# Context and its weights loaded with two neighbouring features per partition, in a gated cross-attention and feed-forward layer

## The chip, the cores and the metric

The kernel runs on all 8 cores of one Trainium2 chip. Each core computes two of the 16 batches with every weight; no core talks to another. The metric is the device time of the slowest core in microseconds (us), and a measurement is the median of several runs.

## The reference

For each batch: 256 tokens of x, 256 tokens of context, model width 256, 16 heads of 16 columns, causal attention, and then a feed-forward part with eight low-rank experts of which two are chosen per token. Everything is float32.

```
n   = layernorm(x)
q, k, v = n @ wq.T, ctx @ wk.T, ctx @ wv.T          # 16 heads of 16
x   = x + tanh(g_xattn) * (softmax(causal(q k.T / 4)) v) @ wo.T
n   = layernorm(x)
out = x + tanh(g_ffn) * sum over experts e of gate_e *
      (relu(n @ wi.T + bi + (n @ A_e.T) @ B_e.T) @ w2.T + bo)
```

What matters here: the contraction of the key and value projections runs over the 256 context features, and a sum over features has no order of its own. Queries need the layer norm of x; keys and values need only the context.

## The kernel before

The host hands every core its context transposed, `ctxT`, 256 features by 512 tokens (two batches of 256), and all weights transposed, so that features are rows. A 256-row operand is held in SBUF as `[128 partitions, 2, columns]`. In `by_rows` partition p holds rows p and 128 + p, so a load takes two separate runs of memory per partition. The helper `project` multiplies with `i` = 0 and 1 in the middle index and adds both products in PSUM.

Each engine runs a program written out by hand; engines meet through semaphores. Two queues issue the loads. SyncE (SP) issues, in this order, the context of batch 0, x of batch 0, `wq`, x of batch 1, `wo`, two halves of `wi`, `w2` and five small ones. ScalarE (ACT) issues `wk`, `wv`, the context of batch 1, `ab` and `wb` before its first computation. A load of 16 shares raises its semaphore to 16 once all have landed.

TensorE (PE) first runs 16 warm-up products on zeros (line 512), then the list `STEPS`. It starts:

```
("k", 0), ("v", 0, 0), ("xT", 0), ("q", 0), ("v", 0, 1), ("S", 0), ("xT", 1), ("S", 1), ...
```

`("k", 0)` (keys of batch 0) waits for `wk` and the context of batch 0; `("v", 0, 0)` waits for `wv` too; `("xT", 0)` (line 448) transposes the normalised x of batch 0; `("q", 0)` waits for `wq` and for ScalarE's copy of that transpose. The keys of batch 1 stand further on. VectorE (DVE) waits for x of batch 0 and runs its layer norm (lines 700 to 708, with the reciprocal square root on GpSimd, line 931), then the same for batch 1, and then the row maxima of the scores.

Of the kernel before, what the change touches and what calls it, by code (L numbers as in the profile page):

```python
# [14 lines left out]
P = 128  # L15
CORES = 8
ALL_BATCH, SEQ, D = 16, 256, 256
NB = ALL_BATCH // CORES
# [116 lines left out]
def flamingo_layer(nc, x, ctxT, g_xattn, g_ffn, wqT, wkT, wvT, woT, wiT, bi, w2T, bo, abT, bT, gate_b, out):  # L135
    with ExitStack() as ctx:
        def sb(name, shape, dt=F32):
            return ctx.enter_context(nc.sbuf_tensor(name, shape, dt))

        def sem(name):  # L140
            return ctx.enter_context(nc.semaphore(name))
# [8 lines left out]
        wq, wk, wv, wo = (sb(n, [P, DK, D]) for n in ("wq", "wk", "wv", "wo"))  # L150
# [17 lines left out]
        cin = sb("cin", [P, DK, TOKENS])  # L168
# [36 lines left out]
        full = [sem(f"full{i}") for i in range(8)]  # L205
        taken = [sem(f"taken{i}") for i in range(8)]
        x_loaded = [sem(f"x_loaded{b}") for b in range(NB)]
        c_loaded = [sem(f"c_loaded{b}") for b in range(NB)]
        wq_loaded, wk_loaded, wv_loaded, wo_loaded = (sem(f"{n}_loaded") for n in ("wq", "wk", "wv", "wo"))
        ab_loaded, wb_loaded, w2_loaded, small_loaded = (sem(f"{n}_loaded") for n in ("ab", "wb", "w2", "small"))  # L210
        wi_loaded = [sem(f"wi_loaded{i}") for i in range(DK)]
# [15 lines left out]
        def ps_of(fill):  # L227
            return bank[WHERE[fill][0]]

        def full_sem(fill):  # L230
            return full[WHERE[fill][0]]
# [13 lines left out]
        def wait_free(eng, fill):  # L245
            for old in BEFORE[fill]:
                wait_taken(eng, old)
# [22 lines left out]

        x_rows = x.rearrange("(b t p) d -> b p t d", p=P, t=T)
        out_rows = out.rearrange("(b t p) d -> b p t d", p=P, t=T)
        c_cols = ctxT.rearrange("(n p) (b t) -> b p n t", p=P, b=NB)

        def by_rows(w):
            return w.rearrange("(n p) c -> p n c", p=P)

        block = ctx.enter_context(nc.Block())

        @block.sync  # L280
        def _(sp):
            sp.dma_start(cin[:, :, 0:SEQ], c_cols[0]).then_inc(c_loaded[0], 16)
            sp.dma_start(xin[:, 0:T, :], x_rows[0]).then_inc(x_loaded[0], 16)
            sp.dma_start(wq[:], by_rows(wqT)).then_inc(wq_loaded, 16)
            sp.dma_start(xin[:, T:2 * T, :], x_rows[1]).then_inc(x_loaded[1], 16)
            sp.dma_start(wo[:], by_rows(woT)).then_inc(wo_loaded, 16)
            for i in range(DK):
                sp.dma_start(wi_in[:, i:i + 1, :], by_rows(wiT[i * P:(i + 1) * P])).then_inc(wi_loaded[i], 16)
            sp.dma_start(w2_in[:], by_rows(w2T)).then_inc(w2_loaded, 16)
            sp.dma_start(gates[:, 0:1], g_xattn.rearrange("(a b) -> a b", a=1).partition_broadcast(P)).then_inc(small_loaded, 16)  # L290
            sp.dma_start(gates[:, 1:2], g_ffn.rearrange("(a b) -> a b", a=1).partition_broadcast(P)).then_inc(small_loaded, 16)
            sp.dma_start(bi_sb[:], bi).then_inc(small_loaded, 16)
            sp.dma_start(bo2[:], bo.rearrange("(a b) -> a b", a=1).partition_broadcast(P)).then_inc(small_loaded, 16)
            sp.dma_start(gb_sb[:], gate_b.rearrange("(a b) -> a b", a=1).partition_broadcast(P)).then_inc(small_loaded, 16)
            for n in range(NB * T):
                sp.wait_ge(out_ready, n + 1)
                b, t = divmod(n, T)
                sp.dma_start(out_rows[b][:, t, :], x1[:, n, :]).then_inc(out_stored, 16)
            sp.wait_ge(out_stored, 16 * NB * T)
# [4 lines left out]
        def _(pe):  # L304
# [12 lines left out]
            def project(dst, lhs, rhs, first):  # L317

                for i in range(DK):
                    last = mm(dst, lhs(i), rhs(i), start=first and i == 0, stop=True, skip_group_check=True)  # L320
                return last
# [75 lines left out]
            def step(s):  # L397
# [10 lines left out]
                b = s[1]  # L408
                if kind == "v":
                    t, fill = s[2], ("v", b)  # L410
                    ps = ps_of(fill)
                    if t == 0:
                        wait_free(pe, fill)
                        pe.wait_ge(wv_loaded, 16)
                        pe.wait_ge(c_loaded[b], 16)
                    last = project(ps[:, t * D:(t + 1) * D], lambda i: cin[:, i, b * SEQ + t * P:b * SEQ + (t + 1) * P],
                                   lambda i: wv[:, i, :], t == 0)
                    if t == T - 1:
                        last.then_inc(full_sem(fill), 1)
                    return  # L420
# [11 lines left out]
                    wait_free(pe, s)  # L432
                if kind == "k":
                    pe.wait_ge(wk_loaded, 16)
                    pe.wait_ge(c_loaded[b], 16)
                    for m in range(DK):
                        last = project(ps[:, m * SEQ:(m + 1) * SEQ], lambda i: wk[:, i, m * P:(m + 1) * P],
                                       lambda i: cin[:, i, b * SEQ:(b + 1) * SEQ], m == 0)
# [11 lines left out]
                elif kind == "mT":  # L450
                    n = s[1]
# [4 lines left out]
                elif kind == "AV":  # L456
                    n = s[1]
                    b, g = divmod(n, GROUPS)
# [10 lines left out]
                elif kind == "oT":  # L469
                    t = s[2]  # L470
# [43 lines left out]
            for s in STEPS:  # L514
                step(s)

        @block.scalar
        def _(act):
# [95 lines left out]
                    nc.scalar.activation(h_hi[:, slots_of(n).start + j, :], hidden[:, n % HSLOTS, j, :], ACT.Identity,  # L614
                                         bias=bi_sb[:, c:c + 1]).then_inc(h_hi_ready, 1)

            act.dma_start(wk[:], by_rows(wkT)).then_inc(wk_loaded, 16)
            act.dma_start(wv[:], by_rows(wvT)).then_inc(wv_loaded, 16)
            act.dma_start(cin[:, :, SEQ:2 * SEQ], c_cols[1]).then_inc(c_loaded[1], 16)
            act.dma_start(ab_in[:], by_rows(abT)).then_inc(ab_loaded, 16)  # L620
            act.dma_start(wb_in[:], by_rows(bT)).then_inc(wb_loaded, 16)

# [392 lines left out]
```

## Time and profile before

| | |
|---|---|
| median of three runs | 102.93 us (102.75 to 103.04) |
| the profiled execution's own time | 103.4 us |
| its span on the slowest core, core 3 | 101.7 us |
| spans of the eight cores | 98.9 to 101.7 us |
| TensorE busy on core 3 | 95.1 us, 93% |
| VectorE, ScalarE, GpSimd busy | 53.9, 43.7, 33.7 us |
| traffic of core 3 | 5.67 MB in 5227 packets |

The span runs from the first to the last instruction of a core; 1.7 us of the execution's own time lie outside it. The chain of work that ended last is 84% TensorE and 8% the load of x, so the table alone says that the kernel is bound by TensorE; what TensorE does in its first twelve microseconds has to be read from closer views.

### The profile page before, as it was taken

The numbers are of one execution on the slowest core, as the hardware profiler recorded it, in microseconds if no ns is written. First come the engines' busy times: TensorE is split into PE (matmuls) and PEld (weight loads), VectorE is DVE, ScalarE is ACT, GpSimd is POOL, SyncE is SP. The second block draws the span as 40 slices with busy tenths as digits, with TensorE's granted clock in tenths as the row PEclk, the third lists the DMA queues.
The fourth block names the chain that finished last, engine by engine and source line by source line (L and its number), as shares of the span: only waits on it lengthen the run. The fifth ranks groups of instructions, "written<-read, shape, count | busy, mean of one in ns | idle before, by whom it ended". The sixth has DMA issues, their size and how long they took to land.

```text
span 101.7 us, 2353 instructions; the slowest of 8 cores (98.9 to 101.7 us)
## 1 busy us (share of the span) xinstructions
PE 95.1 (93%) x936; PEld 79.0 (78%) x936; DVE 53.9 (53%) x169; ACT 43.7 (43%) x89; POOL 33.7 (33%) x65
## 2 busy tenths in 40 slices
PE   5996769999999999999999999999999999999990
PEld 1336467677878767878767989899999999999980
DVE  4002650860716018688942554346795397798921
ACT  0220047459374871532399114413730628645400
POOL 6400220009996569999189600002000000000000
PEclk9999999999999999999999999999999999999999
DMA  0979999711000000000000000000000000000113
GB/s 9 182 201 313 298 325 338 237 24 47 0 0 6 0 0 10 3 0 0 6 0 3 6 0 0 0 0 0 0 6 0 0 0 6 0 0 0 57 46 106
DMA packets 5227, 5.67 MB, mean 56 GB/s; under 512 B 864, under 2 KB 4832, under 8 KB 5216
## 3 DMA queue, kind: packets, MB, share of 16 engines
q1 hardware_dynamic: 3984, 4.07, 13.4%
q10 hardware_dynamic: 1232, 1.45, 5.0%
q8 instruction: 7, 0.11, 0.4%
q14 instruction: 4, 0.03, 0.1%
HBM read 5.00 MB, written 0.52 MB: 54 GB/s over the span
## 4 chain that ended last, share of the span: by engine, by line
PE 84%; DMA 8%; DVE 3%; issue 1%; POOL 1%; ACT 1%; SPq 0%
PE psum L310 26%; PE psum L320 12%; PE psum L337 11%; PE psum L363 8%; DMA xin<-in_x 8%; PE psum L385 7%; PE psum L467 6%; PE psum L368 4%; PE psum L448 2%; PE psum L455 2%; PE psum L475 2%; PE psum L393 2%; PE psum L497 1%; PE psum L481 1%; DVE stats L700 1%
## 5 line engine op out<-in xcount | busy, mean ns | idle before, releaser
L895 POOL TENSOR_SCALAR_AFFINE_SELECT scratch<-scratch 128x256 f32<-128x256 f32 x32 | 11.9, 411 | 11.7 <-ACT scratch L554 11.7
L720 DVE TENSOR_REDUCE maxima<-psum 128x2 f32<-128x256 f32 x16 | 6.7, 421 | 16.2 <-PE psum L368 16.2
L554 ACT ACTIVATE scratch<-psum 128x768 f32<-128x768 f32 x16 | 12.1, 809 | 4.5 <-PE psum L393 4.4
L721 DVE TENSOR_REDUCE maxima<-psum 128x2 f32<-128x512 f32 x16 | 10.9, 683 | 0.0
L931 POOL TENSOR_TENSOR norm<-norm,minus_half 128x2 f32<-128x2 f32 x4 | 2.8, 694 | 23.8 <-DVE norm L705 23.8
L602 ACT ACTIVATE scratch<-psum,bi_sb 128x256 f32<-128x256 f32 x16 | 6.5, 473 | 7.5 <-PE psum L310 6.7
L310 PE MATMUL psum<-x2T_hi,wi_hi 128*128 128x256 f32 x32 | 9.4, 293 | 0.0
L310 PE MATMUL psum<-aT_hi,wb_hi 128*128 128x256 f32 x32 | 9.3, 291 | 0.0
L310 PE MATMUL psum<-x2T_hi,wi_lo 128*128 128x256 f32 x32 | 9.0, 282 | 0.0
L310 PE MATMUL psum<-aT_hi,wb_lo 128*128 128x256 f32 x32 | 9.0, 282 | 0.0
L310 PE MATMUL psum<-x2T_lo,wi_hi 128*128 128x256 f32 x32 | 9.0, 281 | 0.0
L337 PE MATMUL psum<-w_hi,h_hi 128*128 128x256 f32 x32 | 9.0, 281 | 0.0
L337 PE MATMUL psum<-w_lo,h_hi 128*128 128x256 f32 x32 | 9.0, 281 | 0.0
L310 PE MATMUL psum<-aT_lo,wb_hi 128*128 128x256 f32 x32 | 9.0, 281 | 0.0
L337 PE MATMUL psum<-w_hi,h_lo 128*128 128x256 f32 x32 | 9.0, 280 | 0.0
L363 PE MATMUL psum<-k,q 32*128 32x256 f32 (+1 forms) x128 | 8.9, 349 | 0.0
L363 PEld LDWEIGHTS psum<-k,q 32*128 32x128 f32 x128 | 6.8, 184 | 2.5 <-issue 1.6
L385 PE MATMUL psum<-q,k 32*128 32x128 f32 (+1 forms) x128 | 8.6, 349 | 0.0
L614 ACT ACTIVATE h_hi<-scratch,bi_sb 128x256 fp32r<-128x256 f32 x16 | 7.2, 503 | 3.2 <-PE psum L337 3.2
L385 PEld LDWEIGHTS psum<-q,k 32*128 32x128 f32 x128 | 6.5, 184 | 2.3 <-issue 1.8
L815 DVE SCALAR_TENSOR_TENSOR h_lo<-scratch,bi_sb,h_hi 128x256 fp32r<-128x256 f32 x16 | 7.0, 480 | 1.1 <-ACT h_hi L614 1.0
L512 PE MATMUL psum<-zeros 128*128 128x512 bf16 x16 | 6.2, 573 | 1.3 <-DVE zeros L826 1.3
(104 smaller groups left out, 212.1 us busy)
## 6 DMA issues: line engine op xcount, KB each, us to landing
wi_in<-in_wiT SPq DMA_DIRECT2D x2, 512.0 KB, 13.2
w_in<-in_w2T SPq DMA_DIRECT2D x1, 1024.0 KB, 15.1
xin<-in_x SPq DMA_DIRECT2D x2, 256.0 KB, 9.1
wb_in<-in_bT ACTq DMA_DIRECT2D x1, 512.0 KB, 12.3
out<-x SPq DMA_DIRECT2D x4, 128.0 KB, 1.7
wk<-in_wkT ACTq DMA_DIRECT2D x1, 256.0 KB, 7.6
cin<-in_ctxT SPq DMA_DIRECT2D x1, 256.0 KB, 7.2
wv<-in_wvT ACTq DMA_DIRECT2D x1, 256.0 KB, 8.5
```

Source lines behind the costliest of these rows:

```text
L310: last = mm(dst, lhs[a](i), rhs[b](i), start=first, stop=True, skip_group_check=True)
L320: last = mm(dst, lhs(i), rhs(i), start=first and i == 0, stop=True, skip_group_check=True)
L337: last = mm(result(b, t), a[:, slot, t * P:(t + 1) * P], w2[w][:, c, :], start=(c == 0 and k == 0 and t < banks), stop=True, skip_group_ch ...
L363: mm(dst, q[rows, m, t * P:(t + 1) * P], k[rows, m, 0:(t + 1) * P], start=(t == 1), stop=False, skip_group_check=True)
L385: mm(dst, k[rows, m, kt * P:(kt + 1) * P], q[rows, m, kt * P:SEQ], start=(kt == 0), stop=False, skip_group_check=True)
L554: nc.scalar.activation(probs[:, n % PROB_SLOTS, 2 * half:2 * half + 2, :], score_banks(fill)[:, :, 0:EDGE], ACT.Exp, scale=SCALE).then_inc ...
L602: last = nc.scalar.activation(relu1[:, n % HSLOTS, j, :], ps_of(fill)[:, j * SEQ:(j + 1) * SEQ], ACT.Relu, bias=bi_sb[:, c:c + 1])
L614: nc.scalar.activation(h_hi[:, slots_of(n).start + j, :], hidden[:, n % HSLOTS, j, :], ACT.Identity, bias=bi_sb[:, c:c + 1]).then_inc(h_hi ...
L720: v.tensor_reduce(maxima[n % 2][:, 0, at], ps[:, :, 0:P], AX.X, ALU.max, negate=True)
L721: v.tensor_reduce(maxima[n % 2][:, 1, at], ps[:, :, P:EDGE], AX.X, ALU.max, negate=True).then_inc(taken_sem(fill), 1)
L815: v.scalar_tensor_tensor(out=h_lo[:, slots_of(n).start + j, :], in0=hidden[:, n % HSLOTS, j, :], scalar=bi_sb[:, c:c + 1], in1=h_hi[:, slo ...
L895: p_.affine_select(out=blk, in_=blk, pattern=[[0, T], [1, P]], compare_op=ALU.is_ge, fill=0.0, base=0, channel_multiplier=-1).then_inc(mas ...
```

## The change

The keys' and values' weights and the context are laid out so that partition p holds the neighbouring rows 2p and 2p + 1 (`by_pairs`). Those two rows lie side by side in memory, so a partition's share of a weight is one run of 2 KB, where it was two of 1 KB. `i` now selects even or odd features, the same for both operands of a product, and the two products still add up to the whole sum. The context of both batches goes in one transfer of 512 KB, one run of 4 KB per partition, in the place in SP's queue where that of batch 0 was; keys and values of batch 0 therefore wait for both batches' context. `wq` moves from third on SP's queue to third on ScalarE's, where the context of batch 1 was, and keeps its layout.

```diff
+        def by_pairs(w):
+            return w.rearrange("(p n) c -> p n c", p=P)
...
-            sp.dma_start(cin[:, :, 0:SEQ], c_cols[0]).then_inc(c_loaded[0], 16)
+            sp.dma_start(cin[:], by_pairs(ctxT)).then_inc(c_loaded, 16)
             sp.dma_start(xin[:, 0:T, :], x_rows[0]).then_inc(x_loaded[0], 16)
-            sp.dma_start(wq[:], by_rows(wqT)).then_inc(wq_loaded, 16)
             sp.dma_start(xin[:, T:2 * T, :], x_rows[1]).then_inc(x_loaded[1], 16)
...
-                    pe.wait_ge(c_loaded[b], 16)
+                    pe.wait_ge(c_loaded, 16)
...
-            act.dma_start(wk[:], by_rows(wkT)).then_inc(wk_loaded, 16)
-            act.dma_start(wv[:], by_rows(wvT)).then_inc(wv_loaded, 16)
-            act.dma_start(cin[:, :, SEQ:2 * SEQ], c_cols[1]).then_inc(c_loaded[1], 16)
+            act.dma_start(wk[:], by_pairs(wkT)).then_inc(wk_loaded, 16)
+            act.dma_start(wv[:], by_pairs(wvT)).then_inc(wv_loaded, 16)
+            act.dma_start(wq[:], by_rows(wqT)).then_inc(wq_loaded, 16)
```

SyncE's queue from the program's start, before: each row is a load, its tile, its source and its shape, where `128x2x256` means two runs of 256 numbers in each of 128 partitions.

```order
L282 DMA cin<-in_ctxT 128x2x256
L283 DMA xin<-in_x 128x2x256
L284 DMA wq<-in_wqT 128x2x256
L285 DMA xin<-in_x 128x2x256
L286 DMA wo<-in_woT 128x2x256
L288 DMA wi_in<-in_wiT 128x1024 x2
```

And of the change, `128x1024` being one run of 1024 numbers per partition:

```order
L285 DMA cin<-in_ctxT 128x1024
L286 DMA xin<-in_x 128x2x256
L287 DMA xin<-in_x 128x2x256
L288 DMA wo<-in_woT 128x2x256
L290 DMA wi_in<-in_wiT 128x1024 x2
```

One load fewer stands in the queue, the first one has grown to twice its size, and x of batch 1 has moved up to directly behind x of batch 0. ScalarE's queue from the program's start, before:

```order
L617 DMA wk<-in_wkT 128x2x256
L618 DMA wv<-in_wvT 128x2x256
L619 DMA cin<-in_ctxT 128x2x256
L620 DMA ab_in<-in_abT 128x2x136
L621 DMA wb_in<-in_bT 128x1024
L520 ACT_TABLE_LOAD
```

And of the change:

```order
L619 DMA wk<-in_wkT 128x512
L620 DMA wv<-in_wvT 128x512
L621 DMA wq<-in_wqT 128x2x256
L622 DMA ab_in<-in_abT 128x2x136
L623 DMA wb_in<-in_bT 128x1024
L522 ACT_TABLE_LOAD
```

The number of ScalarE's loads is the same; the first two have half as many runs, and the third carries `wq` for the context of batch 1. Nothing else has moved on any engine.

## Rows read from the trace of the kernel before

**Rows 1.** The cores: time from first to last instruction, mean granted TensorE clock.
```profile
core 1: 98.9 us, clock 1.000
core 2: 99.9 us, clock 1.000
core 3: 101.7 us, clock 1.000
```

**Rows 2.** Two stretches of core 3; columns as named in its head.
```profile
core 3: us, PE busy (x) PEld busy (x) DVE busy (x) ACT busy (x) POOL busy (x), PEclk, DMA share, GB/s
12.02:30.00 17.98, 17.15 (x167) 13.06 (x168) 8.03 (x20) 11.15 (x20) 7.58 (x13) 1.00 0.46 148
30.00:60.00 30.00, 29.85 (x407) 23.73 (x408) 17.15 (x51) 14.75 (x28) 22.10 (x39) 1.00 0.01 3
```

**Rows 3.** Chain of core 3 that ended last: start us, us, what.
```profile
1.30 8.16 DMA xin<-in_x
...
9.48 0.77 DVE stats L700 x2
...
12.02 0.78 PE psum L448 x4
...
13.55 2.83 PE psum L320 x12
```

**Rows 4.** The same chain, core 1.
```profile
1.30 5.31 DMA xin<-in_x
...
9.17 0.77 PE psum L448 x4
```

**Rows 5.** The same chain, core 2.
```profile
7.44 2.59 PE psum L320 x12
```

**Rows 6.** TensorE, core 3: start us, us, engine, line, operation, tiles, count, idle before.
```profile
1.25 6.18 PE L512 MATMUL psum<-zeros 128*128 128x512 bf16 x16 [1.25 <-DVE zeros L826]
8.48 1.97 PE L320 MATMUL psum<-cin,wk 128*128 128x256 f32 x8 [1.05 <-DMA wk<-in_wkT]
10.29 1.03 PE L320 MATMUL psum<-wv,cin 128*128 128x256 f32 x4
```

**Rows 7.** DMA issues, core 3: queue, count, KB each, median us from issue to landing.
```profile
wk<-in_wkT ACTq DMA_DIRECT2D x1, 256.0 KB, 7.6
cin<-in_ctxT SPq DMA_DIRECT2D x1, 256.0 KB, 7.2
wv<-in_wvT ACTq DMA_DIRECT2D x1, 256.0 KB, 8.5
wq<-in_wqT SPq DMA_DIRECT2D x1, 256.0 KB, 9.2
cin<-in_ctxT ACTq DMA_DIRECT2D x1, 256.0 KB, 9.7
...
ab_in<-in_abT ACTq DMA_DIRECT2D x1, 136.0 KB, 10.6
```

**Rows 8.** The loads of x, core 3: from issue to landing.
```profile
DMA to landing us min/median/max: 8.2/9.1/10.0
```

**Rows 9.** When core 3 issued four of them: start us, us, queue, line.
```profile
1.80 0.46 SPq L284 DMA_DIRECT2D wq<-in_wqT  x1
2.31 0.74 SPq L285 DMA_DIRECT2D xin<-in_x  x1
...
1.85 0.49 ACTq L619 DMA_DIRECT2D cin<-in_ctxT  x1
2.37 0.74 ACTq L620 DMA_DIRECT2D ab_in<-in_abT  x1
```

**Rows 10.** DMA traffic of core 3 from 2.00 us to the landing at 9.46 us.
```profile
DMA packets 1651, 1.59 MB, mean 213 GB/s; under 512 B 85, under 2 KB 1650, under 8 KB 1651
```

**Rows 11.** Two early stretches of core 3; columns as in group 2.
```profile
3.00:7.00 4.00, 4.00 (x12) 1.50 (x11) 0.00 (x0) 1.28 (x1) 0.56 (x2) 1.00 0.89 178
7.00:9.00 2.00, 0.95 (x6) 0.49 (x4) 0.00 (x0) 0.00 (x0) 0.00 (x0) 1.00 1.06 332
```

More of the change, by code:

```diff
@@ L207, in flamingo_layer @@
         x_loaded = [sem(f"x_loaded{b}") for b in range(NB)]
-        c_loaded = [sem(f"c_loaded{b}") for b in range(NB)]
+        c_loaded = sem("c_loaded")
         wq_loaded, wk_loaded, wv_loaded, wo_loaded = (sem(f"{n}_loaded") for n in ("wq", "wk", "wv", "wo"))
@@ L272, in flamingo_layer @@
         out_rows = out.rearrange("(b t p) d -> b p t d", p=P, t=T)
-        c_cols = ctxT.rearrange("(n p) (b t) -> b p n t", p=P, b=NB)
         def by_rows(w):
             return w.rearrange("(n p) c -> p n c", p=P)
+        def by_pairs(w):
+            return w.rearrange("(p n) c -> p n c", p=P)
         block = ctx.enter_context(nc.Block())
@@ L434, in step @@
                     pe.wait_ge(wk_loaded, 16)
-                    pe.wait_ge(c_loaded[b], 16)
+                    pe.wait_ge(c_loaded, 16)
                     for m in range(DK):
```

## Prediction

> **What bounds the kernel now.** I read the cores first, since the metric is the slowest of eight. Core 3 takes 101.7 us, core 2 99.9 and core 1 98.9, at the same granted clock [rows 1]. Eight cores with the same program that differ by 2.8 us have a difference in one place, and the next views look for it. The stretches of core 3 show TensorE busy for 17.15 of 17.98 us from 12.02 on, and for 29.85 of 30.00 us after that [rows 2]: from 12.02 us the kernel is TensorE's, and little waits. The chain that ended last shows what stands before 12.02: the load of x of batch 0, issued at 1.30 and landed 8.16 us later, at 9.46; then the layer norm; then the transpose at 12.02, and the queries at 13.55 [rows 3]. In the same chain on core 1 that load took 5.31 us, landing at 6.61, and the transpose started at 9.17 [rows 4]. Both go from landing to transpose in 2.56 us, and in both the span less the transpose's start is 89.7 us (101.7 - 12.02, 98.9 - 9.17). So the rule of this kernel is: **span = start of the first transpose + 89.7**, and on the slowest core that start is the landing of x of batch 0 + 2.56. Every tenth by which this load lands later or earlier on the last core is a tenth of the result.
>
> There is a floor under it. TensorE must have run warm-up, keys and values of batch 0 before the transpose. On core 2 the 12 products of the latter two took 2.59 us from 7.44 on, without a pause [rows 5], so the transpose could not start before 10.03; on core 3 the warm-up ends at 7.43 (1.25 + 6.18), the keys wait 1.05 us for `wk` until 8.48, and the values' products begin at 10.29 and last 1.03, to 11.32 [rows 6], which leaves 0.70 us to the transpose. Core 3 could gain at most 12.02 - 10.03 = 2.0 us from a faster load.
>
> **The change, part by part.** *Bytes ahead of x.* The two queues share the same engines, so what counts is what both move until x of batch 0 has landed. I take it that they take turns run by run, not byte by byte. This is read off the fourth loads: on ScalarE's queue `ab` has 136 KB in 256 runs, on SP's x of batch 1 has 256 KB in 256 runs. `ab` landed at 2.37 + 10.6 = 12.97, its forerunner (context of batch 1) at 1.85 + 9.7 = 11.55, so `ab` took 1.4 us; x of batch 1 landed at 2.31 + 10.0 = 12.31 and its forerunner `wq` at 1.80 + 9.2 = 11.00, so it took 1.3 us [rows 7 to 9]. Half the bytes in as many runs took the same time.
>
> Before, x of batch 0 is in SP's runs 257 to 512 (context, then x, 1 KB each); in the same turns ScalarE's queue moves its first 512 (`wk`, `wv`). That is 1024 runs and 1024 x 1024 B = 1.05 MB. After, SP has 128 runs of 4 KB and 256 of 1 KB, 384 runs and 0.79 MB; in 384 turns ScalarE's queue moves 128 + 128 runs of 2 KB and 128 of `wq`'s 1 KB, 0.66 MB. Together 768 runs and 1.44 MB: **a quarter fewer runs, 0.39 MB more**. At the 332 GB/s of 7 to 9 us, where the load ran steadily [rows 11], 0.39 MB are 1.18 us.
>
> *What the longer runs give back.* From 3 to 7 us the traffic ran at 178 GB/s with the DMA engines 89% busy [rows 11]; against 332 that is 4.00 x (332 - 178) / 332 = 1.9 us lost. If such losses come by the run, a quarter fewer runs save 0.46 us; if by the byte, nothing. No row tells which; I take half, 0.23 us. Sum: 1.18 - 0.23 = **+0.95 us**.
>
> The bounds. Down: if the whole time went by runs, the 7.46 us from 2.00 to 9.46 would shrink by a quarter, x would land at 7.6 and the transpose start at 10.2, 1.9 us earlier. Up: in those 7.46 us the core moved 1.59 MB [rows 10], though only 1.05 MB stand in line up to this load, so the last of its 16 shares was a laggard, whose 64 KB came at 8.6 KB per us. Its share of the extra, 24 KB, at that pace is +2.8 us. I stay near the steady rate's end, since from 7 us on, when it made up its lag, it moved at the steady one.
>
> *Longer runs in themselves.* At the steady rate, would 4 KB runs go faster than 1 KB runs? The nearest row says the engines are fully busy (1.06) at 332 GB/s with runs of 1 KB [rows 11]. The Trainium skill, HBM Reference, Specifications (TRN2), gives each of two cores that stream from one stack an effective 358 GB/s. By that limit the extra bytes are an estimated 1.1 us instead of 1.18 and longer runs cannot pay for them; the trace agrees so far as 332 lies just under it. The skill's page DMA: Bandwidth & Descriptors, Why small descriptors are slow (HBM only), puts the fixed price of a packet at about 3 cycles beside one cycle per 32 B. By my estimate from it, a KB costs 35 cycles in 1 KB runs, 33.5 in 2 KB and 32.8 in 4 KB, and the change still adds about 1.1 us; that speaks against rival A below. No run here shows the 3 cycles alone.
>
> *Keys wait for both batches' context.* The keys need 128 runs of 4 KB and 128 of 2 KB, 0.79 MB, in place of 0.52 MB: at 332 GB/s +0.8 us, so on core 3 they start at 9.3 instead of 8.48 and with the 2.84 us to the values' end (8.48 to 11.32) TensorE is free at 12.1. The transpose then comes at 12.02 + 0.95 = 12.97. Cost nothing; the cover is the later x, 0.8 us of it. On cores where x landed early the warm-up until 7.43 covers. If x were not late, this step would cost what 12.1 exceeds 12.02.
>
> *`wq` on the other queue.* It now lands about when x does, since both end with turn 384 of their queues. It is needed 4.09 us after x lands (9.46 to 13.55). Nothing. *x of batch 1* moves ahead by one load, 640 runs of SP instead of 1024; it landed at 12.31 just when VectorE, behind batch 0's norm, could use it, and now comes earlier than batch 0's norm is done. No gain either, as VectorE is then still busy with batch 0. *Keys of batch 1* had their context at 11.55, long before; no change. Later weights have the same bytes ahead of them as before, and everything that uses them shifts later. No instruction count on a compute engine changes.
>
> **Sum.** The profiled execution took 103.4 us, 0.5 above the median of 102.93; its last landing was evidently a late one. Its own time would become 103.4 + 0.95 = 104.3. The same difference on the median: **103.9 us**, +0.9%.
>
> **The rivals.** *(A) Faster: the loads go by the run.* Place: the stretch from 2 to 7 us. Speaks for it: the rate there is 178 GB/s at 89% busy, so single runs took long for another reason than bytes, and with 256 runs fewer there are fewer occasions. Against: the 332 GB/s behind it at 1 KB runs. It decides once more than 1.2 us of the 7.46 go away with the runs. Price: between -0.4 and the -1.9 worked out, in the middle -1.0: 101.9.
> *(B) No change: both effects cancel.* The full 1.9 us of loss vanish by more than half because of the larger runs, 1.18 - 1.0: 103.0.
> *(C) Later still: the keys become the bound.* If `wk` or the combined context lags by one laggard share more than x does, TensorE is free only at 12.1 + 1.5 or so, giving +1.6: 104.5. Against: on each share the context stands ahead of x in the same queue, so it can only be `wk` or `wv`, which now have half the runs.
> *(D) The clock.* TensorE's pause before the transpose grows from 0.70 to about 0.9 us, with 1.05 and the keys' 0.8 more before. If the granted clock fell from 2.4 to 1.2 GHz in it, the next few microseconds of products would take twice as long: +3, 107. Against: it stayed at 1.00 through the pauses of 1.05 and 0.70 us [rows 2, 6, 11].
> *(E) The longer runs are cut up again* into 1 KB on their way. Then x of batch 0 ends with SP's run 768, and as many of ScalarE's stand beside them: 1.57 MB, 0.52 more than before, +1.6 us, 104.5. The order listing has them as single runs of 1024 and 512 numbers; whether they are moved as such no row shows.
>
> **How the numbers follow.** A change of this kernel can be told from no change at about 0.3%, 0.3 us. Forecast (slower, own range 103.3 to 105.2): 0.60. C 0.04, D 0.01, E 0.02, A 0.18, B 0.15. So slower 0.67, same 0.15, faster 0.18. The range reaches down into A, to 102.2, and up past C towards the laggard's bound (102.93 + 2.8 = 105.7), to 105.1; what it leaves out is a part of A, the laggard's extreme and D, about 2 in 10.
>
> **What would show it.** In the profile after: x of batch 0 lands 8.5 to 9.5 us after its issue on the slowest core, and later than before on most cores; span less first transpose stays at 89.7; more bytes moved before that landing, at no higher rate in the steady stretch; keys wait for the context until about 9; x of batch 1 and `wq` do not appear as anyone's long wait. Wrong if the rate between 3 and 7 us rises well above 178 GB/s on the late cores, or if x lands no later although 0.39 MB more stand before it.

## The result and the profile after

The changed kernel took 105.66, 106.38, 107.29 and 116.31 us in four runs, 106.84 in the median, where the kernel before took 102.99 beside it; the ratio, from the first two of these, is 1.0292, with a 95% interval of 1.0215 to 1.0369. Measured again as the run `e5_after_again` it gave 1.0261 (1.0183 to 1.0338). It is about 2.7% slower, three times the 0.9% that was forecast and above the range. In some executions, of either kernel, some cores keep a lowered clock to the end (112 us and more), and ratios leave out these and any that lie over 1.5% above the fastest or in which one half of the eight cores ran over 1% longer at a lower clock.

The cores of the changed kernel's profiled execution, which took 105.66 us, span and mean granted TensorE clock, beside those of [rows 1]:

```profile
core 0: 102.4 us, clock 1.000
core 1: 103.8 us, clock 0.967
core 2: 103.9 us, clock 0.982
core 3: 102.3 us, clock 0.980
core 4: 103.3 us, clock 0.980
core 5: 103.9 us, clock 0.966
core 6: 103.2 us, clock 0.980
core 7: 101.9 us, clock 0.983
```

Seven of eight clocks are below 1.000, by up to 0.034. Of before, all eight lay between 0.996 and 1.000. On the page of the slowest core, core 5, the 40 slices of the span show where:

```profile
PE   5996399999999999999999999999999999999990
...
PEclk9999755999999999999999999999999999999999
```

A slice is 2.6 us. The granted clock reads 9 (full) in the first four, then 7, 5 and 5 tenths from 10.4 to 18.2 us, and 9 again to the end. The chain that ended last on core 5, to be read against [rows 3]:

```profile
1.25 7.54 DMA xin<-in_x
...
8.81 0.76 DVE stats L702 x2
...
11.34 1.03 PE psum L450 x4
...
13.13 5.45 PE psum L322 x12
```

x of batch 0 was issued at 1.25 and landed at 8.79; from there to the first transpose it is 2.55 us, as before. What comes behind is new: the 12 products of queries and values take 5.45 us, where the same 12 took 2.83 on core 3 before [rows 3]. TensorE on core 5, against [rows 6]:

```profile
1.26 5.35 PE L514 MATMUL psum<-zeros 128*128 128x512 bf16 x16 [1.26 <-DVE zeros L828]
6.45 1.89 PE L322 MATMUL psum<-cin,wk 128*128 128x256 f32 x8
8.64 1.13 PE L322 MATMUL psum<-wv,cin 128*128 128x256 f32 x4 [0.30 <-DMA wv<-in_wvT]
11.34 1.01 PE L450 MATMUL psum<-ident,xn 128*128 128x128 f32 x4 [1.57 <-DVE xn L710]
13.13 3.75 PE L322 MATMUL psum<-xT,wq 128*128 128x256 f32 x8 [0.78 <-ACT xT L522]
```

The keys start at 6.45 without a wait, the values' products end at 9.77, and then TensorE pauses 1.57 us until the transpose, where core 3 had 0.70 us before. Behind four small transposes it pauses another 0.78 us. The windows of core 5 give the clock of that stretch (the column ahead of the last two), against [rows 2] and [rows 11]:

```profile
core 5: us, PE busy (x) PEld busy (x) DVE busy (x) ACT busy (x) POOL busy (x), PEclk, DMA share, GB/s
3.00:7.00 4.00, 4.00 (x16) 1.97 (x15) 0.00 (x0) 1.28 (x1) 0.57 (x2) 1.00 0.99 251
7.00:9.00 2.00, 1.70 (x9) 1.17 (x8) 0.19 (x1) 0.00 (x0) 0.00 (x0) 1.00 1.11 276
11.30:18.40 7.10, 6.28 (x16) 4.37 (x16) 2.12 (x8) 1.77 (x3) 0.69 (x1) 0.52 1.00 331
18.40:30.00 11.60, 11.55 (x130) 8.82 (x129) 5.85 (x12) 7.38 (x15) 4.69 (x9) 1.00 0.06 15
30.00:60.00 30.00, 29.86 (x409) 23.38 (x410) 15.20 (x41) 16.75 (x31) 24.33 (x42) 1.00 0.01 3
```

From 11.30 to 18.40 us the granted clock is 0.52, which is the level of 1.2 GHz; outside it is 1.00. The loads, against [rows 7] and [rows 8], KB and microseconds to landing:

```profile
cin<-in_ctxT SPq DMA_DIRECT2D x1, 512.0 KB, 5.0
...
wk<-in_wkT ACTq DMA_DIRECT2D x1, 256.0 KB, 5.2
wv<-in_wvT ACTq DMA_DIRECT2D x1, 256.0 KB, 7.4
wq<-in_wqT ACTq DMA_DIRECT2D x1, 256.0 KB, 9.7
```

```profile
DMA to landing us min/median/max: 7.5/8.2/8.9
```

So two things moved. **The load.** x of batch 0 landed 6.5 us after its issue before, in the mean of the eight cores (5.3 to 8.2), and 7.7 us after (6.8 to 8.7): 1.2 us later in the mean, and on the last core 0.5. **The clock.** Span less first transpose was 89.7 to 89.9 us on every core before; now it is 89.9 on core 0, whose clock held, 91.3 to 91.6 on the five cores where it fell once, for 3.4 us, and 92.6 on cores 1 and 5, where it was down for 6.8 us. The fall began 0.2 to 2.4 us after the start of the first transpose. Core 0, where x landed last of all (9.96 us), took 102.4 us, and the slowest cores, 2 and 5 with 103.9, are two whose clock fell.

### The profile page after: what moved, and what is told of

Same layout as the page of the kernel before. It is cut to its first block, busy times and chain, and to the rows that moved or that the text cites. A ratio compares the mean times of both kernels' runs of the same rounds, so it can differ in the third digit from the quotient of the medians.

```text
span 103.9 us, 2352 instructions; the slowest of 8 cores (101.9 to 103.9 us)
## 1 busy us (share of the span) xinstructions
PE 97.1 (93%) x936; PEld 80.5 (77%) x936; DVE 53.7 (52%) x169; ACT 43.8 (42%) x89; POOL 33.8 (33%) x65
## 2 busy tenths in 40 slices
DMA packets 4571, 5.67 MB, mean 55 GB/s; under 512 B 848, under 2 KB 3792, under 8 KB 4560
## 4 chain that ended last, share of the span: by engine, by line
PE 85%; DMA 7%; DVE 3%; issue 1%; POOL 1%; ACT 1%; SPq 0%
PE psum L312 25%; PE psum L322 14%; PE psum L339 11%; PE psum L365 8%; DMA xin<-in_x 7%; PE psum L387 7%; PE psum L469 6%; PE psum L370 4%; PE psum L450 3%; PE psum L457 2%; PE psum L477 2%; PE psum L395 2%; PE psum L499 1%; PE psum L483 1%; DVE stats L702 1%
## 5 line engine op out<-in xcount | busy, mean ns | idle before, releaser
L802 DVE SCALAR_TENSOR_TENSOR scratch<-psum,minus_bi,scratch 128x256 f32<-128x256 f32 x16 | 7.0, 477 | 0.5 <-DVE x L790 0.5
```

The costliest lines, as they stand in the source:

```text
L802: last = v.scalar_tensor_tensor(out=hidden[:, n % HSLOTS, j, :], in0=ps_of(fill)[:, j * SEQ:(j + 1) * SEQ], scalar=minus_bi[:, c:c + 1], i ...
```

## The experiments

Theory 1: two costs, a later landing (small on the slowest core) and a fall of the granted clock that the longer pause ahead of the first transpose sets off. Theory 2: the later start alone, as forecast. Theory 3: the new layout costs time in the body of the kernel.

**e1: work in the pause.** After the values of batch 0:

```diff
             for s in STEPS:
                 step(s)
+                if s == ("v", 0, 0):
+                    for _ in range(6):
+                        mm(bank[7], zeros[:, 0:P], zeros[:], start=True, stop=True)
```

> The change, with six more products on zeros (512 columns each, result unused) on TensorE between the values of batch 0 and the transpose of x of batch 0, where the changed kernel's profile has pauses of 1.1 to 1.6 us. Theory 1, two costs (x lands later, and the granted clock falls to half after the pauses): the granted clock stays at 1.00 on nearly all cores, span less first transpose comes back to 89.7 to 90.2 us where the change has 91 to 92.6, the transposes start as late as in the change, and the time is 103.5 to 104.8 us. Theory 2, the later x alone: no gain, 105.5 to 107 us. Theory 3, something in the body of the kernel (the new layout) costs time: span less transpose stays at 91 or more.

Measured: 104.24 us against 103.78 of before on that chip, ratio 1.0043 (1.0003 to 1.0083). Its slowest core's TensorE and clock:

```profile
7.94 1.97 PE L322 MATMUL psum<-cin,wk 128*128 128x256 f32 x8 [0.82 <-DMA wk<-in_wkT]
10.14 1.13 PE L322 MATMUL psum<-wv,cin 128*128 128x256 f32 x4 [0.23 <-DMA wv<-in_wvT]
11.10 1.46 PE L520 MATMUL psum<-zeros 128*128 128x512 bf16 x6
12.85 0.76 PE L450 MATMUL psum<-ident,xn 128*128 128x128 f32 x4 [0.29 <-DVE xn L713]
```

```profile
12.85:30.00 17.15, 16.32 (x156) 12.39 (x160) 7.94 (x20) 10.52 (x19) 6.75 (x12) 1.00 0.47 139
```

The transpose starts at 12.85, later than on any core of the changed kernel, and yet the span is 102.6, because the clock stays at 1.00. Span less first transpose is 89.7 to 90.05 on all eight cores. Six products that compute nothing take the cost from about 2.7% to 0.4%. They do not rule the fall out: two more of its ten executions, left out of the ratio, took 105.52 and 105.86 us with one core at 0.98 each. The kernel before is not free of it either: in 7 of its 21 executions beside e1 one core was at 0.966 to 0.983, and they took 103.78 to 106.53 us. The change made common, on most cores at once, what had been rare. Theories 2 and 3 fall.

**e6: half the filling.** The same with `range(3)`.

> The change with three filler products on zeros instead of six in TensorE's pause before the first transpose. If the fall of the clock depends on how much of the pause is left idle, half the filling leaves some cores with a lowered clock and others without, and the time lies between that of six fillers and that of the change: 104 to 106 us. If any work in the pause holds the clock, it is that of six fillers; if three do nothing, that of the change.

Measured: ratio 1.0135 (1.0074 to 1.0197), from three of six executions, 105.05 to 105.56 us; in them one or two cores had a lowered clock, where the unedited change beside it had seven or eight in most. The more products, the smaller the cost: none, three and six give 2.6%, 1.35% and 0.4%, the last on another chip.

**e5: the change again**, unedited, on the chip of e6.

> The change itself, unedited, for a comparison on the same chip as the runs beside it. Every theory: 2 to 4% slower than the kernel before, with a lowered granted clock on most cores.

Measured: ratio 1.0261 (1.0183 to 1.0338), 105.65 to 106.69 us in seven runs. In its profile the clock fell on four cores, with pauses of 1.27 to 1.58 us before the transpose, and held on four others with 1.09 to 1.60. A pause of this size does not fix the outcome on one core; on eight cores, of which the slowest counts, it nearly always does.

**e4: only the pause.** In the kernel before, with its transfers untouched:

```diff
             for b in range(NB):
                 dve.wait_ge(x_loaded[b], 16)
+                dve.wait_ge(wq_loaded, 16)
                 layer_norm(xin, b, xn_ready)
```

> The kernel before, transfers untouched, with VectorE's layer norm of batch 0 also waiting for wq to have landed, so that it starts some 1.5 to 2.5 us after x is there. TensorE then pauses 2 to 3 us before the first transpose. Theory 1: the granted clock falls to half for some microseconds in that pause's wake, span less first transpose grows from 89.7 to 91 or more, 106 to 108 us. Theory 2 (only the start shifts): clock stays 1.00, span less transpose stays 89.7, 104.3 to 105 us.

Measured: 108.23 us, ratio 1.045 (1.0367 to 1.0534), just above the range of theory 1. The pauses before the transpose were 2.5 to 4.3 us, longer than the 2 to 3 that I had expected. All eight clocks were lowered (0.964 to 0.984). Core 6, the slowest:

```profile
9.11 1.03 PE L320 MATMUL psum<-wv,cin 128*128 128x256 f32 x4
14.44 1.12 PE L448 MATMUL psum<-ident,xn 128*128 128x128 f32 x4 [4.31 <-DVE xn L708]
```

```profile
13.50:20.30 6.80, 5.08 (x13) 3.89 (x14) 2.55 (x9) 1.34 (x3) 1.14 (x2) 0.50 0.95 320
20.30:30.00 9.70, 9.65 (x102) 7.15 (x101) 3.90 (x8) 6.86 (x14) 2.14 (x5) 1.00 0.07 18
```

No layout and no transfer is changed here, and span less first transpose grows to 91.1 to 92.6 us on its eight cores. A pause alone brings the clock down; the pauses here are longer than the change's 1.05 to 1.63, for which e1 and e6 are the evidence.

**e2: the weights by pairs alone.** The kernel before with `by_pairs` for `wk` and `wv`, and the context in the same pairing but still one transfer per batch, in runs of 1 KB:

```diff
-        c_cols = ctxT.rearrange("(n p) (b t) -> b p n t", p=P, b=NB)
+        c_cols = ctxT.rearrange("(p n) (b t) -> b p n t", p=P, b=NB)
...
-            act.dma_start(wk[:], by_rows(wkT)).then_inc(wk_loaded, 16)
-            act.dma_start(wv[:], by_rows(wvT)).then_inc(wv_loaded, 16)
+            act.dma_start(wk[:], by_pairs(wkT)).then_inc(wk_loaded, 16)
+            act.dma_start(wv[:], by_pairs(wvT)).then_inc(wv_loaded, 16)
```

> The kernel before with only the layout changed: key and value weights in 2 KB runs, context by pairs too but still one transfer per batch in 1 KB runs, wq third on SP's queue. Bytes ahead of x are those of before if the queues share by the byte; if they take turns run by run, ScalarE's queue moves 0.26 MB more while SP's does its 512 runs. Turns by the run: x of batch 0 lands some 0.8 us later, 103.4 to 104.5 us, more if the clock falls. Shares by the byte: 102.5 to 103.3 us. Large runs being faster in themselves: below 102.7 us.

Measured: 105.46, 106.08 and 106.22 us, and two executions at 116 with cores lowered to the end, against 103.78 of before; no ratio is given. It is about 2 us slower, and in the profile five cores had a lowered clock. x of batch 0 landed 0.8 us later in the mean (8.6 us against 7.8; it was issued 0.2 us later), as turns by the run had it, though the bytes that SP's and ScalarE's first two loads bring are those of before. `wk` came far earlier, on core 6:

```profile
cin<-in_ctxT SPq DMA_DIRECT2D x1, 256.0 KB, 5.3
wk<-in_wkT ACTq DMA_DIRECT2D x1, 256.0 KB, 4.2
wv<-in_wvT ACTq DMA_DIRECT2D x1, 256.0 KB, 5.6
```

```profile
6.49 1.89 PE L323 MATMUL psum<-cin,wk 128*128 128x256 f32 x8
8.22 1.03 PE L323 MATMUL psum<-wv,cin 128*128 128x256 f32 x4
11.58 1.04 PE L451 MATMUL psum<-ident,xn 128*128 128x128 f32 x4 [2.34 <-DVE xn L711]
```

Keys and values are done at 9.25, and TensorE pauses 2.34 us for a later x. Pulling the one load forward and pushing the other back opened the pause from both ends.

**e10: e2 and the six filler products.**

> The weights-by-pairs variant of e2 with the six filler products. Theory 1: x of batch 0 lands about 0.8 us later than before in the mean, as in e2, the clock holds, and the 2.5 us of e2 shrink to 0 to 0.8 us: 103.0 to 104.3 us. If the 2 KB runs had a cost of their own in the body of the kernel, it stays near 106.

Measured: ratio 1.0044 (0.9990 to 1.0098); 103.28 to 103.89 us in the four undisturbed ones of twelve executions, no clock lowered in the profile. x landed at 8.7 us in the mean, as in e2. Of some 2 us, the fillers take back nearly all.

**e3: the context merged, the old layout.** The change with `by_rows` in all three places, so the context comes in 256 runs of 2 KB, the weights in runs of 1 KB:

```diff
-            sp.dma_start(cin[:], by_pairs(ctxT)).then_inc(c_loaded, 16)
+            sp.dma_start(cin[:], by_rows(ctxT)).then_inc(c_loaded, 16)
...
-            act.dma_start(wk[:], by_pairs(wkT)).then_inc(wk_loaded, 16)
-            act.dma_start(wv[:], by_pairs(wvT)).then_inc(wv_loaded, 16)
+            act.dma_start(wk[:], by_rows(wkT)).then_inc(wk_loaded, 16)
+            act.dma_start(wv[:], by_rows(wvT)).then_inc(wv_loaded, 16)
```

> The change with the old layout: both batches' context in one transfer, in two runs of 2 KB per partition, the weights in runs of 1 KB, wq third on ScalarE's queue. 0.26 MB more stand ahead of x on its own queue. Turns by the run: x of batch 0 lands about 0.8 us later than before (0.4 us less late than in the change); by the byte 1.6 us later. Theory 1 (two costs): 103.8 to 106 us with a lowered clock on some cores; the long 4 KB run being the culprit: back to 103.0.

Measured: 103.88 us, ratio 1.0025 (0.9994 to 1.0057), not told from no change. x landed at 8.8 us in the mean, as late as in e2, but `wk` came later too. Core 3:

```profile
1.26 5.03 PE L514 MATMUL psum<-zeros 128*128 128x512 bf16 x16 [1.26 <-DVE zeros L828]
8.65 1.97 PE L322 MATMUL psum<-cin,wk 128*128 128x256 f32 x8 [2.37 <-DMA wk<-in_wkT]
10.46 1.03 PE L322 MATMUL psum<-wv,cin 128*128 128x256 f32 x4
12.20 0.76 PE L450 MATMUL psum<-ident,xn 128*128 128x128 f32 x4 [0.72 <-DVE xn L710]
```

Most of the wait now lies before the keys, 2.37 us of it, with 0.72 before the transpose, and the clock stays at 1.00. Over the eight cores the pause before the transpose is 0.6 us in the mean (none to 1.15). My expectation of 103.8 to 106 us held at its low end only, and the lowered clock in it came on one core in two of ten executions (104.00 and 104.65 us).

**e9: the pause moved.** The change with the keys waiting for `wv` too:

```diff
                     pe.wait_ge(wk_loaded, 16)
+                    pe.wait_ge(wv_loaded, 16)
```

> The change with the keys of batch 0 waiting for wv as well as wk. Nothing later depends on it: keys then start at 8.8 us in the mean instead of 6.9, keys and values end at 11.4, just as the transpose becomes ready at 11.5. The idle time moves from the pause before the transpose to the one between warm-up and keys. Theory 1a, the clock falls because of a pause of over 1 us right there: clock holds, 103.4 to 104.5 us. Theory 1b, the total of idle time after the warm-up counts wherever it lies: clock falls as in the change, 105.5 to 107 us.

Measured: of eight executions, seven had cores lowered to the end, and the eighth took 105.78 us with four lowered clocks, so no ratio is given and the time does not bear out 1a; it lies in the range of 1b. The profile helps on single cores: cores 2 to 6 paused 0.9 to 2.5 us before the keys and not at all before the transpose, their clock held and span less transpose is 89.6 to 89.9. On core 7 the pause before the keys was 2.80 us and the clock fell before it ended:

```profile
9.16 1.97 PE L322 MATMUL psum<-cin,wk 128*128 128x256 f32 x8 [2.48 <-DMA wv<-in_wvT]
10.96 1.03 PE L322 MATMUL psum<-wv,cin 128*128 128x256 f32 x4
12.07 0.76 PE L451 MATMUL psum<-ident,xn 128*128 128x128 f32 x4
```

```profile
10.15 3.42 PE L322 MATMUL psum<-cin,wk 128*128 128x256 f32 x8 [2.80 <-DMA wv<-in_wvT]
```

Moving the pause helped on most cores of this execution and is no cure. As a version it is not better than the change by this measurement.

**e7, e11, e12: a version that could beat both.** The kernel before, x of batch 0 first on SP's queue, the transpose ahead of the keys:

```diff
-            sp.dma_start(cin[:, :, 0:SEQ], c_cols[0]).then_inc(c_loaded[0], 16)
             sp.dma_start(xin[:, 0:T, :], x_rows[0]).then_inc(x_loaded[0], 16)
+            sp.dma_start(cin[:, :, 0:SEQ], c_cols[0]).then_inc(c_loaded[0], 16)
...
-    ("k", 0), ("v", 0, 0), ("xT", 0), ("q", 0),
+    ("xT", 0), ("k", 0), ("v", 0, 0), ("q", 0),
```

> The kernel before with x of batch 0 first on SP's queue, its context second, and the first transpose ahead of the keys in TensorE's order. x lands where the context did (mean 5.7 us), the transpose runs right behind the warm-up at 7 to 8, keys and values start when the context lands (mean 7.8) and the queries follow at once, 2.6 us later, where before they came 4.1 us after x. Theory 1: queries start at 10.5 to 12.1 us instead of 11.95 in the mean and 13.55 at worst, no long pause, clock 1.00, 101.5 to 102.8 us against 103.0 to 103.8 of before, 1 to 1.4% faster. Rival: the pause now before the keys lowers the clock, and the gain is lost. Rival: keys wait on, since SP's second load lands later than that: same time as before.

> The kernel of e7 once more, whose profile had four cores with a lowered clock from 13 us to the end, and four undisturbed ones with spans of 98.5 to 100.5 us. If that was the chip, the time here is 101.3 to 102.5 us, some 1 to 1.5% faster than the kernel before; if the variant itself brings it on, again 112 to 113 us.

> The kernel of e7 and e11 a third time, on another chip if that is to be had. Undisturbed runs at 101.7 to 102.5 us against 102.9 to 103.6 of before would make it the version that beats both; runs at 112 to 113 us on this chip as well, beside a kernel before that is undisturbed in most of its runs, would mean that the variant brings the lowered clock on itself.

Measured: in e7 all six runs had cores lowered to the end, 112.6 to 113.2 us. In e11 one of six was undisturbed, 102.12 us beside about 103.2 of before. In e12 three of seven were, 102.07 to 102.35, ratio 0.9858 (0.9791 to 0.9924). The slowest core of e11:

```profile
8.29 0.67 PE L448 MATMUL psum<-ident,xn 128*128 128x128 f32 x4 [0.59 <-DVE xn L708]
9.55 1.96 PE L320 MATMUL psum<-cin,wk 128*128 128x256 f32 x8 [0.59 <-DMA cin<-in_ctxT]
11.35 1.03 PE L320 MATMUL psum<-wv,cin 128*128 128x256 f32 x4
12.22 1.89 PE L320 MATMUL psum<-xT,wq 128*128 128x256 f32 x8
```

The transpose is done while the context is on its way, and the queries follow the values without a pause, at 12.22, against 13.55 on the slowest core before [rows 3]. Undisturbed, it is 1.4% faster than the kernel before. But 15 of its 19 runs had cores lowered to the end, against 21 of 44 of the kernel before beside them. In each of the three comparisons its share is the higher one: 6 of 6 against 11 of 17, 5 of 6 against 7 of 16, 4 of 7 against 3 of 11, all on one chip, as the third could not be had on another. Whether the variant brings that on or met it, these runs do not settle.

**e8: the same two moves in the change.**

> The change with the same two moves: x of batch 0 ahead of the merged context, the first transpose ahead of the keys. Keys wait for 0.39 MB more than in the same variant of the kernel before, so they start 1 to 1.2 us later, after a pause behind the transpose. Theory 1: slower by 1 to 1.5 us than that variant if the clock holds, by 2.5 to 4 where it falls; still faster than the change, 102.5 to 105.5 us. If the run length were what hurts, both would be as slow as the change.

Measured: ratio 1.001 (0.9899 to 1.0121). Of the seven of its fourteen executions without cores lowered to the end, the one with all clocks full took 102.67 us, those with one or two lowered 103.8 to 104.5. In the profile three cores paused 2.35 to 2.44 us before the transpose, and on two of them the clock fell. At full clock it is 0.3 to 0.6 us slower than e11 and e12 (102.07 to 102.35); where a clock falls, the rest of what the moves bring is gone.

## Why the prediction was wrong

The direction held, and x was later in the mean by about what its first term said. The size did not hold, since the sum had nothing for the clock. Going through its steps:

*Span = first transpose + 89.7.* Holds at full clock: e1, e3 and e10 have 89.5 to 90.05 on all cores but one (90.45, where `wq` landed late). It has no term for the clock, and the change made one necessary. Nor is the last landing the last core any more, since a lowered clock weighs more than a late x.

*x of batch 0 lands 0.95 us later.* Measured 1.2 us in the mean of the cores, and in three more profiles with the same transfers (e1, e5, e6) 1.1 to 1.7, so that the match with my 1.18 is in part luck. The 0.23 that I gave back for fewer runs rested on a loss that did shrink: from 3 to 7 us a core moved 222 GB/s before and 256 after, in the mean of the eight. On the cores where x came last it was 178 and 193 before and 235 and 230 after, which is one of my two signs of being wrong. The side estimate of about 1.1 us from the cycles per KB adds up to 1.0; the sum did not rest on it. The turns by the run are borne out by e2, where nothing ahead of x grew on its own queue and it landed 0.8 us later. But the slowest core is not the mean one. In [rows 3] the last landing was a laggard at 9.46, and the change's last one is 9.96; with the clock held (e1) the whole of this costs 0.4% (0.0 to 0.8), about 0.45 us. Here the forecast was about twice too high.

*"Keys wait for both batches' context", starting at 9.3, and with it "TensorE's pause before the transpose grows from 0.70 to about 0.9 us".* **This is the step that failed**, and with it the clock, which the sum put at nothing: rival D's chance of 0.01 hung on this pause. I added 0.8 us to a laggard's start. In fact the keys started at 6.9 us in the mean, where they had started at 7.2: `wk` in half as many runs landed at 6.25 against 6.2, and warm-up covers the start. With TensorE done no later and x 1.2 us later, the pause grew from 0.4 us in the mean (none to 0.72) to 1.4 (1.05 to 1.63). The prediction had what it takes: it says that warm-up covers the keys where loads come early, and there its own 0.95 us on top of 0.4 makes 1.35.

*Rival D, "it stayed at 1.00 through the pauses of 1.05 and 0.70 us".* Those were pauses of the kernel before, and the 1.05 stood ahead of the keys. In e3 and e9 a pause there of up to 2.5 us left the clock alone, while a pause of 1.05 us ahead of the transpose was followed by a fall on core 3 of the changed kernel, and one of 0.93 on core 1 of e2. The price of +3 that I gave it is near the upper end of what it cost: +1.5 to +2.9 us in span less transpose. The Trainium skill's page TensorE: Matmul & The Clock Gate, HAM oscillation, tells of a kernel whose TensorE waits for data and starts its next work at the lower clock. This trace agrees, with 0.52 from 11.30 to 18.40 us, and it does so after waits shorter than those of the page's example.

*Rivals A and B* fell: x landed later on average, by about the steady rate's price. *C* fell, since the keys were no later. *E* fell: the packets of the whole execution, before and after, show the longer runs moved whole.

```profile
DMA packets 5227, 5.67 MB, mean 56 GB/s; under 512 B 864, under 2 KB 4832, under 8 KB 5216
DMA packets 4571, 5.67 MB, mean 55 GB/s; under 512 B 848, under 2 KB 3792, under 8 KB 4560
```

From 2 KB up to 8 KB there are 5216 - 4832 = 384 packets before and 4560 - 3792 = 768 after, and the 384 more are the 128 runs of 4 KB and 256 of 2 KB. `wq` and x of batch 1 made nobody wait for long, except `wq` on core 5 of e3.

So of the 2.7%: 0.4 from the landing, and the rest, some 2.3, from the clock, shown by e1 (it goes in eight of ten executions), e6 (it goes in part) and e4 (it comes without the change).

What stays open: why on one core the clock falls at a pause and on the next one it holds at the same (1.58 us both ways in e5; 1.61 held on core 0 of the change); and whether the long-lasting lowered clock of e7 is the variant's.

## What to carry to other kernels

A load's delay can be paid twice if TensorE idles for it: once as time, and once more as products at half the clock afterwards. Before moving loads, write down for each of the first steps when its work is done and when its operand lands, on the mean core and on the last one, and compare the pauses; a load that comes *earlier* ahead of a late one lengthens the pause as well. The two queues here took turns about by the run, so longer runs on the one held up the other (0.8 us in e2); put what the critical chain needs first, or keep TensorE busy while it waits.

## What the runs showed of the hardware

With the change's longer runs a core moved 256 GB/s from 3 to 7 us, in the mean of the eight, against 222 before, and 270 against 255 from 7 to 9 us; the single rows of cores 5 and 3 (276 after, 332 before [rows 11]) mislead here, as cores differ by more than that. A packet of 1 KB took 46 ns in the median on every core of the change, one of 2 KB 84 and one of 4 KB 159, so a KB took 46, 42 and 40 ns. From these the extra ahead of x is an estimated 0.8 us of the 16 engines' time, where I had 1.18 at the steady rate. A queue whose loads have half as many runs gets its data earlier at the other queue's expense: in e2 `wk` landed at 4.0 us in the mean instead of 6.2, while x, on the other queue, landed 0.8 us later. And the place of a pause seems to count beside its length, though no run varied the place alone at a fixed length: 2.48 us before a long block of products (e9, core 3) cost no clock, 1.57 us before four small transposes and another 0.78 us of idle time (the change, core 5) cost 2.9 us. Length still counts: at 2.80 us before the same long block (e9, core 7) the clock fell.
